# Four layers in one launch: a new order and a third buffer in the recurrent steps, store waits at the loads, two banks for the last pieces, two row groups for the latent sums

### What is the reference?

```python
def recurrent_block(x, state, ...):
    xa = ln(x)                                            # V_LN1, F_XT
    sx = shift(xa) - xa
    xxx = tanh((xa + sx * maa_x) @ maa_w1)                # F_W1, five fields of 32
    xk, xw, xv, xr, xg = (xa + sx * (maa_stack[j] + xxx[j] @ maa_w2[j]) for j in range(5))   # A_XK ... A_XG
    w = exp(-exp(time_decay + tanh(xw @ td_w1) @ td_w2))  # A_PD1, A_PD2
    r, k, v = xr @ Wr.T, xk @ Wk.T, xv @ Wv.T             # A_PR, A_PK, A_PV
    g = silu(xg @ Wg.T)                                   # G_PG
    for t in range(256):
        a = k[t][:, None] * v[t][None, :]
        out[t] = r[t] @ (u * a + s)                       # the u part is A_CF
        s = a + w[t][:, None] * s
    x1 = x + groupnorm(out) * g @ Wo.T                    # C_OT, C_WO
    xc = ln(x1)                                           # V_LN2, V_NORM2, D_XT
    rr = sigmoid((xc + sx2 * maa_r) @ Wfr.T)              # D_FR
    kk = square(relu((xc + sx2 * maa_k) @ Wfk.T))         # D_FK
    return x1 + rr * (kk @ Wfv.T)                         # D_FV
```

### What was edited?

The order of the jobs in a step is new: A_XG is done three slots earlier by TensorE's order, F_XT one slot earlier, A_PR one slot later, F_W1 in slot 14 ahead of A_CF, and the first layer norm (V_LN1) three or four slots earlier. A_PD1 and F_W1 leave the alternation of D0 and D1 and go to the guest bank, and the guest pieces of slot 14 move to slot 13. The waits for stores at the end of a layer are taken out, and the loads of the next layer wait for the stores that they read. The guest pieces of the last step alternate between both halves of V. The centred value weights are made in four parts and not in two. In the latent layer the reciprocal sums are kept twice, in partitions 0 and 32, and the four products that spread them alternate between the two.

```diff
-JOBS = (A_XK, G_PG, D_XT, A_PK, C_OT, D_FR, A_XV, D_FK, A_XW, A_PV, A_XR, D_FV, A_PD1, C_WO, A_PD2, A_PR,
-        A_XG, F_XT, A_CF, F_W1) = range(20)
+JOBS = (A_XK, G_PG, D_XT, A_PK, C_OT, D_FR, A_XV, D_FK, A_XW, A_PV, A_XR, D_FV, A_PD1, C_WO, A_XG, A_PD2,
+        F_XT, A_PR, F_W1, A_CF) = range(20)
...
-BUFFER = {A_XK: 0, G_PG: 1, D_XT: 0, A_PK: 1, C_OT: 0, D_FR: 1, A_XV: 0, D_FK: 1, A_XW: 0, A_PV: 1, A_XR: 0, D_FV: 1,
-          A_PD1: 0, C_WO: 1, A_PD2: 0, A_PR: 1, A_XG: 0, F_XT: 1, A_CF: 0, F_W1: 1}
+NARROW = 2
+BUFFER = {A_PD1: NARROW, F_W1: NARROW, **{j: i % 2 for i, j in enumerate(j for j in JOBS if j not in (A_PD1, F_W1))}}
...
 PE_SLOTS = [[A_XK, G_PG], [D_XT, A_PK], [C_OT], [D_FR], [A_XV], [D_FK], [A_XW], [A_PV], [],
-            [A_XR, D_FV, A_PD1, C_WO], [], [A_PD2], [A_PR, A_XG], [F_XT, A_CF], [], [F_W1]]
-ACT_SLOTS = [[], [G_PG, D_XT], [V_SQUARE, A_PK, C_OT], [], [D_FR], [D_FK], [], [A_PV], [], [], [A_PD1], [A_PD2],
-             [A_PR, V_NORM2], [V_LN1], [F_XT], [F_W1]]
-DVE_SLOTS = [[A_XK], [G_PG, D_XT], [], [], [C_OT, A_XV], [], [A_XW], [], [], [A_XR, D_FV],
-             [V_LN1, C_WO, V_LN2], [], [], [A_PR, A_XG], [F_XT], [A_CF]]
-POOL_SLOTS = [[A_XK], [], [], [], [A_XV], [], [A_XW], [], [], [], [A_XR, V_LN2], [V_LN1], [], [A_XG], [], []]
+            [A_XR, D_FV, A_PD1, C_WO], [A_XG], [A_PD2], [F_XT], [A_PR], [F_W1, A_CF], []]
+ACT_SLOTS = [[], [G_PG, D_XT], [V_SQUARE, A_PK, C_OT], [], [D_FR], [D_FK], [], [A_PV], [], [], [V_LN1, A_PD1], [A_PD2],
+             [V_NORM2], [F_XT], [A_PR], [F_W1]]
+DVE_SLOTS = [[A_XK], [G_PG, D_XT], [], [], [C_OT, A_XV], [], [A_XW, V_LN1], [], [], [A_XR, D_FV],
+             [C_WO, A_XG, V_LN2], [], [], [F_XT], [A_PR], [A_CF]]
+POOL_SLOTS = [[A_XK], [], [], [], [A_XV], [], [A_XW], [V_LN1], [], [], [A_XR, V_LN2], [A_XG], [], [], [], []]
...
+def wait_pieces(sp, s, layer, batch=None):
+    for i in range(2):
+        outs = [p.out for p in PIECES[layer] if p.product < 0 and p.out % 2 == i and batch in (None, p.batch)]
+        if outs:
+            sp.wait_ge(s[f"guest_out{i}"], 16 * (max(outs) // 2 + 1))
...
+        narrow = guest_bank[:, 0:T]
...
-        centred_out = [k["VV"][:, :].rearrange("p (i n) -> p i n", n=E), D[0][:, :, :]]
+        centred_out = [D[0][:, 0, :], D[0][:, 1, :], wrep, k["O"][0][:, :]]
...
+        def bank_of(p):
+            return k["V"][1 - (p.made - [x for x in pieces_here if x.t == B][0].made) % 2] if p.t == B else guest_bank
...
-            return D[at], dcm[at]
+            return (narrow, None) if at == NARROW else (D[at], dcm[at])
...
                 pipeline(sp, layer, body)
-                sp.wait_ge(s["x_stored"], up_to(layer, 16 * B, 16 * B))
-                for i in range(2):
-                    sp.wait_ge(s[f"guest_out{i}"], 16 * (pieces_here[-1].out + 1) // 2)
-                if products:
-                    sp.wait_ge(s["prod_stored"], 16 * 4)
...
+                    if j in (A_PD1, F_W1):
+                        slot = [j in x for x in PE_SLOTS].index(True)
+                        ahead = [p for p in pieces_here if (p.t, p.slot) < (st.first_t, slot)]
+                        if ahead or layer:
+                            earlier = ahead[-1].made + 1 if ahead else pieces_here[0].made
+                            pe.wait_ge(s["guest_read"], st.at(earlier, 8))
...
+                def after_narrow(st, slot):
+                    if in_step(st.first_t, F_W1) and slot >= 14:
+                        pe.wait_ge(s["tanh1"], up_to(st.n(-2), 8, 8))
+                    elif in_step(st.first_t - 1, F_W1):
+                        pe.wait_ge(s["tanh1"], up_to(st.n(-1), 8, 8))
+                    if in_step(st.first_t, A_PD1) and slot >= 9:
+                        pe.wait_ge(s["tanh_d"], up_to(st.n(-1), 4, 4))
...
# latent layer
+                sp.wait_ge(s["x_stored"], 16)
                 sp.dma_start(xtok[0][:, :, :], xs[0]).then_inc(s["l_x"], 16)
...
+                wait_pieces(sp, s, 0, 0)
                 load_keys(0)
...
-                        for c in range(NC):
-                            m = pe.matmul(dense0[:, c, :], expand[:, c * P:(c + 1) * P], invT, start=True, stop=True)
+                        for c in range(2):
+                            for i in range(2):
+                                at = slice((2 * i + c) * P, (2 * i + c + 1) * P)
+                                m = pe.matmul(dense0[:, 2 * i + c, :], expand[DH * i:DH * i + NH, at], invT[i],
+                                              start=True, stop=True)
...
-                        act.activation(invT, turned_sums, ACT.Copy).then_inc(s["l_inv_turned"], 1)
+                        for x in invT:
+                            m = act.activation(x, turned_sums, ACT.Copy)
+                        m.then_inc(s["l_inv_turned"], 1)
...
# cross layer
+                    sp.wait_ge(s["x_stored"], 16 * B + 16 * (n + 1))
                     sp.dma_start(xtok[i][:, :, :], xs[n]).then_inc(s[f"x_x{i}"], 16)
+                    wait_pieces(sp, s, 1, n)
                     sp.dma_start(kT[i][:, :, :], keys[n]).then_inc(s[f"x_kv{i}"], 16)
```

More of the change, by code:

```diff
@@ L87 @@
 FIRST_DECAY_AT = 13
-GUEST_SLOTS = ({1: (2, 4, 6, 8, 12, 14), 2: (2, 8, 10, 14), 6: (2, 8, 10, 14), 7: (1, 3, 5, 7, 9, 11, 13, 14), B: range(8)},
-               {0: (2, 4, 6, 8, 10, 14), 1: (2, 4, 6, 8, 10, 14), 2: (2, 8, 10, 14), 6: (2, 8, 10, 14),
+GUEST_SLOTS = ({1: (2, 4, 6, 8, 12, 13), 2: (2, 8, 10, 13), 6: (2, 8, 10, 14), 7: (1, 3, 5, 7, 9, 11, 13, 14), B: range(8)},
+               {0: (2, 4, 6, 8, 10, 13), 1: (2, 4, 6, 8, 10, 13), 2: (2, 8, 10, 13), 6: (2, 8, 10, 14),
                 7: (1, 3, 5, 8, 11, 14), B: range(4)})
-PRODUCT_SLOTS = ({-1: (13, 14), 0: (2, 3, 5, 8, 10, 11)}, {})
+PRODUCT_SLOTS = ({-1: (12, 13), 0: (2, 3, 5, 8, 10, 11)}, {})
 STREAMED = range(2, 7)
@@ L131, in order @@
     return {B - 1: LAST_JOBS, B: END_JOBS}.get(t, JOBS)
-FIRST_BUFFERS = {t: {j: i % 2 for i, j in enumerate(j for j in JOBS if in_step(t, j))} for t in (-1, 0, 1)}
+FIRST_BUFFERS = {t: {A_PD1: NARROW, F_W1: NARROW,
+                     **{j: i % 2 for i, j in enumerate(j for j in JOBS if in_step(t, j) and j not in (A_PD1, F_W1))}}
+                 for t in (-1, 0, 1)}
 def buffer(t, j):
@@ L374, in load_x @@
                     wait_apart(sp, s, s["x_loaded"], up_to(st.n(-2), 16, 0))
+                    if layer == 1:
+                        wait_apart(sp, s, s["l_stored"], up_to(st.t, 16, 16 * 3))
                     sp.dma_start(tm(xin[st.parity]), xs[st.t + 2]).then_inc(s["x_loaded"], 16)
@@ L401, in load_behind @@
                         load_wo_wfr()
+                        sp.wait_ge(s["prod_stored"], 16 * 4)
                         load_guest_weights(wfk, wfv)
@@ L622, in dense @@
                         for c in range(NC):
-                            m = pe.matmul(dt_[:, 0, 0:T], w1[:, c, 0:P], cm(xin[st.parity])[:, c, :],
+                            m = pe.matmul(dt_[:, :], w1[:, c, 0:P], cm(xin[st.parity])[:, c, :],
                                           start=(c == 0), stop=(c == NC - 1))
@@ L639, in dense @@
                                 rows = slice(DM * half, DM * half + DM)
-                                pe.matmul(dt_[rows, 0, 0:T], td1[:, c, rows], cm(mixed_in(st, 2))[:, c, :],
+                                pe.matmul(dt_[rows, :], td1[:, c, rows], cm(mixed_in(st, 2))[:, c, :],
                                           start=(c == 0), stop=(c == NC - 1))
-                            m = pe.matmul(dt_[of_gate, 0, 0:T], w1[:, c, P:P + DM], cm(xin[1 - st.parity])[:, c, :],
+                            m = pe.matmul(dt_[of_gate, :], w1[:, c, P:P + DM], cm(xin[1 - st.parity])[:, c, :],
                                           start=(c == 0), stop=(c == NC - 1))
@@ L658, in centre_v_weights @@
                     for i, dst in enumerate(centred_out):
[L659 to L663, removed]
+                        for o in range(NC):
+                            m = pe.matmul(dst[:, o * P:(o + 1) * P], v_rows_of[o // 2][:, o % 2, i * P:(i + 1) * P],
+                                          centre[:, :], start=True, stop=True)
                         m.then_inc(s["wv_made"], 1)
@@ L683, in product @@
                     m.then_inc(s["guest_made"], 1)
+                def after_narrow(st, slot):
[5 more added lines that the diff above has]
+                        pe.wait_ge(s["tanh_d"], up_to(st.n(-1), 4, 4))
                 def guest_piece(st, p):
+                    after_narrow(st, p.slot)
                     if p.product >= 0:
                         return product(p)
-                    q, x = p.q, context[p.home]
-                    wait(pe, s["guest_read"], st.at(p.made, 8))
+                    q, x, bank = p.q, context[p.home], bank_of(p)
+                    wait(pe, s["guest_read"], st.at(p.made, 8) if p.t < B or p == st.pieces()[0] else p.made - 1)
                     if p.streamed:
@@ L698, in guest_piece @@
                         for o in range(2):
```

(40 more changed lines are left out.)

### Where does the old version spend its time?

One profiled execution on the slowest core, in us unless ns is written; L12 is line 12 of the kernel. 1 busy time (PEld: TensorE's weight loads), 2 busy tenths in 40 slices (PEclk: granted clock), 3 DMA queues, 4 the chain that ended last, 5 costly groups with the idle time before them and its releaser, 6 DMA issues. The chain is left out here.

```text
span 3032.2 us, 38055 instructions
## 1 busy us (share of the span) xinstructions
PE 2696.3 (89%) x13672; PEld 1747.0 (58%) x13672; DVE 1636.5 (54%) x2390; ACT 986.8 (33%) x1811; POOL 1120.0 (37%) x879
## 2 busy tenths in 40 slices
PE   6889999999788799999999999877989989997877
PEld 4556666655455375666656766545656655664445
DVE  2668777877640433434434334215777777777622
ACT  2224333332222433524435334212323333332212
POOL 2766766667320000000000000015676757675300
PEclk9999999999899899999999999888999999998999
DMA  5566544444423200010000000044544444455224
GB/s 179 163 157 159 128 121 124 131 120 116 130 67 145 95 19 23 8 31 17 15 30 1 30 24 1 7 173 110 140 139 126 129 122 116 121 130 151 58 90 160
DMA packets 136939, 288.30 MB, mean 95 GB/s; under 512 B 11040, under 2 KB 54176, under 8 KB 135728
## 3 DMA queue, kind: packets, MB, share of 16 engines
q1 hardware_dynamic: 136752, 285.81, 33.1%
HBM read 241.76 MB, written 44.02 MB: 94 GB/s over the span
## 5 line engine op out<-in xcount | busy, mean ns | idle before, releaser
L1133 DVE TENSOR_TENSOR_SCAN r_ring<-V,r_ring 128x512 f32<-128x512 f32 x512 | 593.5, 1206 | 191.3 <-ACT V L891 179.1
L965 POOL TENSOR_TENSOR r_ring<-r_ring,r_kT 128x1020 f32<-128x1020 f32 x256 | 603.4, 2357 | 0.0
L979 POOL TENSOR_TENSOR r_ring<-r_ring,r_rT 128x1024 f32<-128x1024 f32 x96 | 226.1, 2355 | 204.5 <-DVE r_ring L1133 204.3
L1601 POOL TENSOR_TENSOR l_xnew<-l_xtok,l_b 128x512 f32<-128x512 f32 x16 | 19.9, 1266 | 707.5 <-DMA x_after<-l_xnew 665.0
L954 POOL TENSOR_TENSOR r_m<-r_m,r_ext 128x1024 f32<-128x1024 f32 x80 | 173.7, 2172 | 252.9 <-DVE r_m L1113 252.9
L1315 PE MATMUL D<-l_xnT,l_w 128*128 128x256 f32 x1024 | 240.4, 390 | 13.2 <-DVE l_hidden L1657 7.3
L1393 PE MATMUL D<-l_w,l_hidden 128*128 128x512 f32 x512 | 232.1, 598 | 0.8 <-DVE l_hidden L1657 0.8
L1315 PEld LDWEIGHTS D<-l_xnT,l_w 128*128 128x128 f32 x1024 | 193.0, 193 | 65.8 <-issue 25.4
L1528 ACT ACTIVATE l_probs<-l_probs,l_small 128x512 f32<-128x512 f32 x256 | 182.4, 713 | 120.8 <-DVE l_small L1634 118.7
L727 PE MATMUL O<-r_ring,red 128*32 128x256 f32 x2048 | 166.3, 399 | 52.3 <-POOL r_ring L979 31.3
L1138 DVE TENSOR_TENSOR r_ring<-r_ring,O 128x1024 f32<-128x1024 f32 x160 | 195.3, 1221 | 11.8 <-ACT O L901 6.4
(11 more groups left out here) (215 smaller groups left out, 4724.3 us busy)
## 6 DMA issues: line engine op xcount, KB each, us to landing
r_ring<-v_rows SPq DMA_DIRECT2D x256, 512.0 KB
x_after<-r_xr SPq DMA_DIRECT2D x16, 512.0 KB, 6.8
l_w<-in_l_w SPq DMA_DIRECT2D x2, 4096.0 KB, 25.1
v_rows<-r_vb SPq DMA_DIRECT2D x256, 31.9 KB
r_xin<-in_x SPq DMA_DIRECT2D x8, 512.0 KB, 9.1
r_gc<-in_ctxT SPq DMA_DIRECT2D x8, 512.0 KB, 11.2
r_xr<-in_x SPq DMA_DIRECT2D x8, 512.0 KB, 8.3
l_xtok<-x_after SPq DMA_DIRECT2D x8, 512.0 KB, 3.7
```

The lines of the kernel that those rows point to most:

```text
L965: pool.tensor_tensor(kv[:, :, 1:T], kv[:, :, 1:T], kT[parity][:, c:c + 1, 0:T - 1].broadcast_to([P, 4, T - 1]), ALU.mult).then_inc(s["kv"], 1)
L979: pool.tensor_tensor(ring[g % RING][:, :, :], ring[g % RING][:, :, :], rT[st.parity][:, g // 4:g // 4 + 1, :].broadcast_to([P, 4, T]), ALU ...
L1133: dve.tensor_tensor_scan(half, wrep[:, :], half, 0.0, ALU.mult, ALU.add)\
```

### How long did it take before?

| | before |
|---|---|
| median of three runs | 3048.25 us (3039.22 to 3056.0) |
| profiled execution, own time | 3034.01 us |
| its span | 3032.2 us |
| granted TensorE clock, mean | 0.959 |
| TensorE (PE) busy | 2696.3 us, 89% |
| VectorE (DVE) busy | 1636.5 us, 54% |
| GpSimd (POOL) busy | 1120.0 us, 37% |
| ScalarE (ACT) busy | 986.8 us, 33% |

### What happened to the run time?

Faster: a run takes 3.0% less time than it did.

The median of three runs is 2951.03 us (2950.46 to 2960.2) against 3048.25 us (3039.22 to 3056.0): a ratio of 0.9699, with an interval of 0.9663 to 0.9735. The profiled execution took 2950.46 us, its span is 2948.6 us. The profiled execution of before, 3034.01 us, was faster than each of that kernel's timed runs, so the two traces differ by 83.6 us only.

What follows compares the result with a forecast made beforehand. The prediction took TensorE, working through its list in order, to set the pace of the recurrent steps. Steps 40 us, borders 6 and last pieces 3 made 49 us, from 3048 to 2999 us, range 2962 to 3034.

Steps and rivals of the forecast that it cites:

- Together that is 5.6 us a step: Recurrent steps: TensorE's waits at the moved jobs go, 78 us over about 14 steps, counted half as 40 us.
- F_XT, which waits for the first layer norm: Recurrent steps: TensorE's wait at F_XT, 11.4 us over five waits, 2.3 each, goes with the norm done well ahead.
- A_PR behind F_XT and A_CF behind F_W1: End of a recurrent step: the new order gives TensorE work during reads; part of the 5.6 us a step.
- The third buffer: Recurrent steps: C_WO no longer waits until D_FV has been read, 0.7 us each, part of the 5.6 us a step.
- The waits of 12.8 and 9.1 us: Start of the second recurrent layer: two long waits of TensorE that belong to the start and should stay.
- The latent sums: Latent layer: shorter products but one more copy ahead of them, so no gain.
- The borders: Three layer borders: the load followed the last store by 2.9 us; most of it goes, 6 us.
- Two banks for the last pieces: Guest pieces of the last step: two banks for them give perhaps 3 us.
- The way to the other side: Recurrent steps: each of 16 loses another 1.3 us and gains nothing, about 3069 us; slower by over 0.5%: 0.08.

### Why the prediction had the direction right and the size wrong

The main cause is the one forecast, the new order and the third bank of the recurrent steps. With the old steps put back into the new kernel it took 3030.18 us against 2951.03: the steps carry 79 of the 97 us (about 76 by the ratios to before). The forecast gave them 40, and that is the step that failed: it priced the steps by TensorE's waits alone and put what the waits do to its clock at nothing.

- **"Together that is 5.6 us a step, over about 14 steps 78 us ... so I count half: 40 us."** The 78 are too many: the mean of one wait was taken for every step, but these waits stand in three to six of a layer's seven steps, and in the fourteen they add up to 52 us. They did go, but for 2.6 us, and new ones came, as the halving supposed: in the fourteen steps TensorE is idle for 29 us less, since A_CF now waits for A_PR's reading, the head sums wait for VectorE, and A_PK waits 6 us for GpSimd once a layer. G_PG meets the bank of A_CF, as was said, for 2.1 us a layer. What is missing in the sum is the term of the clock. In the same steps TensorE's busy time fell by another 25 us for the same work, and some 20 of them are the clock by the estimate: it spends 41.0 us at 1.2 GHz where it spent 79.2. Against the new kernel with the old steps the change is idle for 26 us less and busy for 40 us less, of which the clock makes an estimated 35. The waits were priced by their own length; the matmuls that run slower behind them were not. In the kernel before, G_PG behind such waits took 8.69 us against 7.17. So 40 was more than the waiting that went and still too little for the steps.
- **"F_XT, which waits for the first layer norm, 2.3 us each."** True as a row, false as a gain by itself: with the norm alone moved in the kernel before, the time was 3041.6 us, a ratio of 0.999 (0.9977 to 1.0004). F_XT then waited 1.7 us each for the reading of A_PR, the job ahead of it in its bank. The row names the last of two waits that end almost together: in one step of before the reading ended at 353.03 us and the norm at 353.73.
- **"A_PR behind F_XT and A_CF behind F_W1, so that TensorE has work while ScalarE and VectorE read."** Right in sign, and the most valuable part of the steps that was tried alone: with that end of the step put back, and its pieces in their old slot, the time is 2987.81 us, 37 us more. Most of what the steps lose is the clock again: idle time grew by 4 us in fourteen steps, busy time by 25, and the fourteen steps have 78.5 us at 1.2 GHz against 41.0. So the hidden reading hardly shows in the idle time, and the way was in the main another than the one forecast.
- **"The third buffer lets C_WO start without D_FV."** Right, and in the steps it is worth what was counted: with the new order and only two banks the fourteen steps take 10.8 us more, 0.8 us a step where 0.7 were counted. The whole kernel takes 2975.07 us, 24 us more, as the starts of the two layers lose 4.3 and 3.2 us too.
- **The waits of 12.8 and 9.1 us at the second layer's start "should stay".** The first did nearly, at 10.96 us. The second went: F_W1 of the second batch waits 0.47 us there, and from the layer's first product to the first reading of A_CF it is 59.3 us in place of 65.9.
- **The latent sums: "nothing".** 6.9 us in fact: the four products take 1.13 us in place of 1.99 in each of eight batches, and the copy ahead of them costs nothing that can be seen. The whole stage is 9.3 us shorter, and the other 2.4 us go with less time at the lower clock (57.2 us before, 48.3 after). The stage was busy for 985 of 1033 us on TensorE; in such a stage a shorter product is time.
- **The borders: 6 us.** Right in size: from the last store to the first load it is 0.65, 0.92 and 1.18 us in place of 2.57, 3.25 and 3.57 (the first from the end of the store's issue), which is 6.6 us less for the three. With the old waits and the old latent sums together put back it is 2.56, 3.32 and 3.56 us again.
- **Two banks for the last pieces: 3 us.** No run has them alone. With the old steps and everything else new, the first layer's end and border take 206.5 us where before they took 210.8, and 1.9 us of that is the border, so the size fits.
- **The way to the other side** was a loss of 1.3 us in each step, by a norm between the scans and by F_W1 and A_PD1 waiting for the pieces. It didn't come: the seven steps are 25.3 and 29.2 us shorter.

Some 14 us of the result, 97 against the 84 that the traces differ by, lie in no trace: the profiled execution of before was a fast one, and how much of its time runs at the lower clock changes from run to run, from a granted clock of 0.960 at 3035.85 us to 0.952 at 3058.26 us. How the 24 us of the third bank divide outside the steps and the starts of the layers wasn't settled. What the early A_XG gives, and the early norm in the new order, no run has alone.

### What carries over to other kernels?

Where an engine with a granted clock waits in small pieces, price a wait by its length and by what runs slower behind it: here the second term was an estimated 20 us beside 29 us of the first, and against the new kernel with the old steps 35 us beside 26. Count a wait in as many steps as have it. Read the job ahead in the same bank before counting a wait as a gain: F_XT's waits for the norm were 23 us in fourteen steps, and with the norm alone moved ahead the kernel was 2 us faster, as the reading of the job ahead ended at almost the same time. Put a long job between a short one and the job that needs its result, and keep other reads from standing ahead of that chain in a list that runs in order: with the old end of the step, a read of a piece (0.38 us) that stood ahead of F_XT held ScalarE for 4.3 us, and the kernel with the pieces there took 74 us more than with the pieces one slot later.

### What did the runs show of the hardware?

Almost the same idle time of TensorE can go with very different clocks: in the first layer's seven steps it was idle for 46.9 us and at 1.2 GHz for 44.4 us with the old end of the step, against 44.3 and 17.1 us with the new one. The same order of the steps gave 79.2 and 110.4 us at 1.2 GHz in fourteen steps in two kernels' traces, with 118.6 and 115.2 us idle. Spread over two row groups, four products with 16 rows of float32 took 1.13 us in place of 1.99, a factor of 1.76.
